# Between the stages of a four-layer image kernel: statistics kept on chip, weights prepared a stage ahead, and no product of the zero carry

**Profile.** One profiled execution on the slowest core, in us unless ns is written; L12 is line 12 of the kernel. 1 busy time (PEld: TensorE's weight loads), 2 busy tenths in 40 slices (PEclk: granted clock), 3 DMA queues, 4 the chain that ended last, 5 costly groups with the idle time before them and its releaser, 6 DMA issues. The chain is left out here.

```text
span 2727.5 us, 49628 instructions
## 1 busy us (share of the span) xinstructions
PE 2383.6 (87%) x16276; PEld 1653.6 (61%) x16276; DVE 1878.8 (69%) x3588; ACT 1646.2 (60%) x3084; POOL 1013.9 (37%) x1052
## 2 busy tenths in 40 slices
PE   4999999677747767663899999999996999999999
PEld 1333333233315555452788888888885888888887
DVE  6667756566656666668577677776766777777777
ACT  2666666455547867762777877778775333333333
POOL 1222221000014857657433333333330444444444
PEclk9999999899978988887999999999998999999999
DMA  8788755799953757657233333333333223323231
GB/s 290 235 247 245 229 159 143 283 376 372 377 163 108 270 185 261 218 174 265 108 125 138 138 135 111 123 138 138 138 112 125 97 104 115 114 105 115 100 119 54
DMA packets 283659, 481.11 MB, mean 176 GB/s; under 512 B 15922, under 2 KB 149570, under 8 KB 269250
## 3 DMA queue, kind: packets, MB, share of 16 engines
q1 hardware_dynamic: 150066, 412.71, 43.1%
q10 hardware_dynamic: 133520, 67.51, 8.9%
HBM read 292.34 MB, written 168.95 MB: 169 GB/s over the span
## 5 line engine op out<-in xcount | busy, mean ns | idle before, releaser
L1584 PE MATMUL lstm_z<-lstm_hs,lstm_wr 128*128 128x256 f32 x2048 | 485.8, 380 | 0.0
L1584 PEld LDWEIGHTS lstm_z<-lstm_hs,lstm_wr 128*128 128x128 f32 x2048 | 370.3, 191 | 42.9
L1739 POOL TENSOR_TENSOR lstm_xl<-lstm_xn,lstm_xh 128x512 f16<-128x512 f32 x128 | 176.4, 1379 | 452.0 <-ACT lstm_xh L1636 452.0
L1626 ACT ACTIVATE lstm_z<-lstm_z,lstm_bias 128x256 f32<-128x256 f32 x768 | 320.3, 442 | 25.3 <-PE lstm_z L1584 7.9
L1673 DVE TENSOR_TENSOR lstm_prod<-lstm_z,lstm_cell_gate 128x512 f32<-128x512 f32 x256 | 176.9, 691 | 218.9 <-ACT lstm_cell_gate L1626 218.9
L1578 PE MATMUL lstm_z<-lstm_xh,lstm_wh 128*128 128x256 f16 x1024 | 279.7, 273 | 13.2 <-POOL lstm_xl L1739 13.2
L1578 PE MATMUL lstm_z<-lstm_xl,lstm_wh 128*128 128x256 f16 x1024 | 279.7, 273 | 0.0
L1578 PE MATMUL lstm_z<-lstm_xh,lstm_wl 128*128 128x256 f16 x1024 | 279.7, 273 | 0.0
L544 PE MATMUL dw_gate<-dw_xe,dw_vt 128*64 128x512 f32 x512 | 242.5, 596 | 25.4 <-DMA dw_xo<-dw_xe 21.6
L544 PE MATMUL dw_gate<-dw_xo,dw_vt 128*64 128x512 f32 x512 | 242.6, 596 | 0.0
L544 PE MATMUL dw_val<-dw_xe,dw_vt 128*64 128x512 f32 x512 | 241.0, 593 | 0.0
(11 more groups left out here) (288 smaller groups left out, 6587.5 us busy)
## 6 DMA issues: line engine op xcount, KB each, us to landing
dw_xq<-in_x_quads_dram SPq DMA_DIRECT2D x32, 1152.0 KB, 8.5
tri_xin<-x SPq DMA_DIRECT2D x72, 512.0 KB, 3.7
hf<-dw_bt ACTq DMA_DIRECT2D x64, 512.0 KB, 4.5
mix_hin<-hf SPq DMA_DIRECT2D x64, 512.0 KB, 5.6
mix_xin<-in_x_mix_dram SPq DMA_DIRECT2D x64, 512.0 KB, 6.7
lstm_xin<-x SPq DMA_DIRECT2D x32, 1024.0 KB, 8.8
lstm_xres<-x SPq DMA_DIRECT2D x32, 1024.0 KB, 7.0
x<-lstm_xout SPq DMA_DIRECT2D x32, 1024.0 KB, 5.0
```

Of the source, the lines that this page charges most:

```text
L1584: return nc.tensor.matmul(z[q][r % 2][:, g * N:(g + 1) * N], wr[:, GATE_W[g], :], hs[:, q, :], start=False, stop=True, skip_group_check=True)
L1626: return nc.scalar.activation(out, z[q][s][:, g * N:(g + 1) * N], fn, bias=bc[:, GATE_W[g]:GATE_W[g] + 1], scale=DESCALE)
L1739: nc.gpsimd.tensor_tensor(xl[:, k, b, :], xn[:, b, :], xh[:, k, b, :], ALU.subtract).then_inc(xl_done, 1)
```

**Starting point.**

| what | value |
|---|---|
| median of 3 runs | 2732.57 us (2730.63 to 2734.11) |
| profiled execution, its own time / its span | 2729.18 us / 2727.5 us |
| busy: PE, DVE, ACT, POOL | 87%, 69%, 60%, 37% of the span |
| DMA, all five stages | 169 GB/s over the span |
| DMA in the part of mix from 545 to 750 us | busy in nine tenths or more, 372 to 377 GB/s |
| packets of the queue of DMA issues q10 | 133520 packets, 8.9% of 16 engines' span |
| VectorE between two tile pairs of mix, last ones | waits 1.28 us for ScalarE, then 1.28 us of statistics |

**Task.**

```python
def _gn(v, G=32, eps=1e-5):                       # statistics over a whole image and four channels
    g = v.reshape(B_, H_, W_, G, C_ // G)
    m = jnp.mean(g, axis=(1, 2, 4), keepdims=True)
    s = jnp.var(g, axis=(1, 2, 4), keepdims=True)
    return ((g - m) / jnp.sqrt(s + eps)).reshape(v.shape)

x = x + _L0_conv_ref(_gn(x), ...)                 # depthwise convolutions, gates, h @ W_out
x = x + _L1_conv_ref(_gn(x), ...)                 # triangle: g * (_ln(einsum('bikc,bkjc->bijc', a, b)) @ Wz + bz)
x = x + _L2_conv_ref(_gn(x), ...)                 # gated recurrence over the rows of an image
x = x + _L3_conv_ref(_gn(x), ...)                 # row convolution:
...
        rows = jnp.moveaxis(x, 1, 0)
        row0 = rows[0]
        def step(carry, row):
            new = row + jax.nn.relu(conv1d_same(carry, W))
            return (new, new)
        _, outs = jax.lax.scan(step, row0, rows[1:])
```

**Modification.** Two small buffers, one for the statistics of all tiles and one for mean and variance of each image, stay on chip over all stages. The stage that takes the statistics also aggregates them, image by image, and only the last image's aggregate comes behind the last tile. No statistics are stored or read back. The triangle's weights are loaded and split during mix (one small load behind each tile pair's loads, and the VectorE work in eight pieces behind eight tile pairs), with only one product and one operation left in the coefficients' block. The rowconv's weights are loaded at the start of lstm and split by GpSimd at its end. In lstm the first load is that of the input tile, four weight loads are issued by ScalarE, the weights are split in the main block, and the first tile's low parts are made in two halves. The table of the sigmoid set is loaded behind the square root in the coefficients' block. In rowconv the product of the all-zero carry for the first row is gone: the first row is a copy.

```diff
+def aggregate(nc, dve, stats, mv, b, st_done):
+    dve.wait_ge(st_done, (b + 1) * TILES)
+    nc.vector.bn_aggr(mv[:, b, :], stats[:, b * TILES:(b + 1) * TILES, :].rearrange("c t s -> c (t s)"))

 def group_norm_coefficients(...):
             def _(sp):
-                sp.dma_start(st[:, :, :], stats).then_inc(loaded, 16)
-                first_loads(sp)
+                sync_part(sp)
...
             def _(act):
+                if act_part is not None:
+                    act_part(act)
                 act.wait_ge(var_ready, 1)
                 nc.scalar.activation(t[:, 2, :], t[:, 1, :], ACT.Sqrt).then_inc(root_ready, 1)
+                act.preload_act_table_set("sigmoid_and_others")
...
-                dve.wait_ge(loaded, 16)
-                for b in range(B):
-                    last = nc.vector.bn_aggr(mv[:, b, :], st[:, b, :])
-                link(last)

 def stage_mix(...):                                     # SyncE, behind the two loads of tile pair t
+                    if 0 <= t - 2 * DEPTH < len(tri_loads):          # 29 loads
+                        dst, src = tri_loads[t - 2 * DEPTH]
+                        sp.dma_start(dst, src).then_inc(tri_in, 16)
...                                                      # ScalarE, at the end
-                act.wait_ge(st_done, B * TILES)
-                act.dma_start(stats1, st[:, :, :].rearrange("c (b t) s -> c b (t s)", b=B)).then_inc(st_stored, 16)
-                act.wait_ge(st_stored, 16)
                 for k in range(DEPTH):
                     act.wait_ge(stored[k], sent[k][-1])
...                                                      # VectorE
                     stat(t)
+                    if 0 <= t - (2 * DEPTH + len(tri_loads) + 2) < 8:
+                        tri_weights(t - (2 * DEPTH + len(tri_loads) + 2))
+                    elif t % (TILES // 2) == 4 and t > TILES // 2:
+                        aggregate(nc, dve, st, mv, t // (TILES // 2) - 1, st_done)
+                aggregate(nc, dve, st, mv, B - 1, st_done)

 def stage_triangle(...):
-            with nc.Block() as block:                    # the block of 29 weights' loads, 11 linked DVE steps
...                                                      # and two moves of the bias, all of it gone
+        def bias_sum(pe, pm): ...                        # one product, in the coefficients' block
...
+                for b in range(B - 1):                   # VectorE, ahead of the last loop
+                    aggregate(nc, dve, st, mv, b, st_done)

 def stage_lstm(...):
         def first_loads(sp):
+            sp.dma_start(xin[:, 0, :, :], x2_t[:, :, 0:TILE]).then_inc(x_in[0], 16)
             for g in range(GATES):
-                sp.dma_start(w32[:, g, :], wx[g]).then_inc(w_in, 16)
                 sp.dma_start(w32[:, GATES + g, :], wm[g]).then_inc(w_in, 16)
                 sp.dma_start(bc[:, g:g + 1], bias[g].rearrange("a h -> h a")).then_inc(w_in, 16)
...                                                      # TensorE
+                pe.wait_ge(setup, 1)
+                pe.wait_ge(xl_done, HALF)
+                x_part(0, 0, 0)
                 pe.wait_ge(xl_done, B)
-                x_part(0, 0, 0)
                 tile(0, 0, first=True)
...                                                      # GpSimd
+                first_tile()                             # norm 2, split 2, norm 2, split 2
...
+                conv_weights()                           # behind its last tile

 def stage_rowconv(...):
+        def zero_carry(pool):                            # six memsets, in the coefficients' block
-                row(None)
                 row(1)
...                                                      # VectorE, first row
+                        if first and k == 0 and r == 0:
+                            dve.wait_ge(row_ready, B)
+                            nc.vector.tensor_copy(new[:, s, :, :, 0], rows[:, :, :, 0]).then_inc(even_new, 1)
+                            nc.vector.tensor_copy(new[:, s, :, :, 1], rows[:, :, :, 1]).then_inc(odd_new, 1)
```

More of the change, by code:

```diff
@@ L83, in group_norm_coefficients @@
         pm = own.ps("gn_pm", [C, 512])
-        loaded, group_ready, moments, averaged, var_ready, root_ready, step = (
-            n.sem(f"gn_{x}") for x in ("loaded", "group_ready", "moments", "averaged", "var_ready", "root_ready", "step"))
+        group_ready, moments, averaged, var_ready, root_ready, step = (
+            n.sem(f"gn_{x}") for x in ("group_ready", "moments", "averaged", "var_ready", "root_ready", "step"))
         with nc.Block() as block:
@@ L125, in _ @@
                 nc.vector.tensor_tensor(mom[:, 1, :], t[:, 0, :], mv[:, :, 1], ALU.add).then_inc(moments, 1)
+                if dve_part is not None:
+                    dve_part(dve)
                 dve.wait_ge(averaged, 1)
@@ L367, in _, with tri_weights, step @@
                 link(nc.vector.tensor_scalar(u, t, 1.0 / S0, None, ALU.mult))
+                def tri_weights(part):
+                    def step(ins):
+                        ins.then_inc(tri_step, 1)
+                    if part == 0:
+                        step(nc.vector.memset(tri.pbias[:, :, :], 0.0))
+                        dve.wait_ge(tri_in, 16 * len(tri_loads))
+                        step(nc.vector.tensor_scalar(bh[:, :, :], b32[:, :, :], SW, None, ALU.mult))
+                        nc.vector.tensor_scalar(tri.gh[:, :], g32[:, :], SW, None, ALU.mult)
+                        nc.vector.tensor_scalar(tri.ph[:, :, :], p32[:, :, :], SW, None, ALU.mult)
+                        dve.wait_ge(tri_step, 2)
+                        step(nc.vector.scalar_tensor_tensor(bl[:, :, :], b32[:, :, :], SW, bh[:, :, :],
+                                                            ALU.mult, ALU.subtract))
+                        dve.wait_ge(tri_step, 3)
+                    elif part == 1:
+                        nc.vector.scalar_tensor_tensor(tri.gl[:, :], g32[:, :], SW, tri.gh[:, :],
+                                                       ALU.mult, ALU.subtract)
+                        nc.vector.scalar_tensor_tensor(tri.pl[:, :, :], p32[:, :, :], SW, tri.ph[:, :, :],
+                                                       ALU.mult, ALU.subtract)
+                        dve.wait_ge(tri_made, 3)
+                    elif part < 6:
+                        for j in (2 * (part - 2), 2 * (part - 2) + 1):
+                            last = nc.vector.tensor_scalar(blk[:, j, :], wz_rep[:, :], lng[:, 0:1], mask[:, j:j + 1],
+                                                           ALU.mult, ALU.mult)
+                        if part == 5:
+                            step(last)
+                            dve.wait_ge(tri_step, 4)
+                    elif part == 6:
+                        step(nc.vector.tensor_scalar(tri.zh[:, :, :], blk[:, :, :], SW, None, ALU.mult))
+                        dve.wait_ge(tri_step, 5)
+                    else:
+                        nc.vector.scalar_tensor_tensor(tri.zl[:, :, :], blk[:, :, :], SW, tri.zh[:, :, :],
+                                                       ALU.mult, ALU.subtract)
                 for t in range(NP):
@@ L781, in slot_tile, with __init__, stage_triangle @@
     return halves_of(v[:, k, :])[:, :, u * TILE // 2:(u + 1) * TILE // 2]
-def stage_triangle(nc, x1, stats1, wa, ba, wb, bb, ln_g, ln_b, wg, bg, wz, bz, x2, stats2):
+class TriangleWeights:
+    def __init__(self, n, wa, ba, wb, bb, ln_g, ln_b, wg, bg, wz, bz):
+        self.wa, self.ba, self.wb, self.bb, self.ln_g, self.ln_b = wa, ba, wb, bb, ln_g, ln_b
+        self.wg, self.bg, self.wz, self.bz = wg, bg, wz, bz
+        self.ident = n.sb("ident", [P, P])
+        self.gh = n.sb("gh", [C, C], F16)
+        self.gl = n.sb("gl", [C, C], F16)
+        self.ph = n.sb("ph", [C, 2, 2 * CI], F16)
+        self.pl = n.sb("pl", [C, 2, 2 * CI], F16)
+        self.pbias = n.sb("pbias", [P, 2, 2 * CI], F16)
+        self.prow = n.sb("prow", [P, P], F16)
+        self.zh = n.sb("zh", [P, JB, C], F16)
+        self.zl = n.sb("zl", [P, JB, C], F16)
+        self.bgc = n.sb("bg", [C, 1])
+        self.bzc = n.sb("bz", [C, 1])
+        self.wz32 = n.sb("wz32", [CI, C])
+        self.lnb = n.sb("lnb", [CI, 1])
+        self.bzi = n.sb("bzi", [C, 1])
+def stage_triangle(nc, x1, tri, x2, st, mv):
     n = Names(nc, "tri")
@@ new lines, in stage_triangle, with dram_tiles, first_loads, bias_sum @@
+        bias_summed = n.sem("bias_summed")
+        def dram_tiles(v, i, k):
+            rows = halves_of(v[:, bass.ds(i * (4 * TILE), 4 * TILE)])
+            return rows[:, :, k * TILE:(k + 1) * TILE]
+        def first_loads(sp):
+            for k in range(2):
+                sp.dma_start(halves_of(xin[:, k, :]), dram_tiles(x1, 0, k)).then_inc(x_in[k], 16)
+        def bias_sum(pe, pm):
+            nc.tensor.matmul(pm[:, 256:257], tri.wz32[:, :], tri.lnb[:, :], start=True, stop=True
+                             ).then_inc(bias_summed, 1)
```

(87 more changed lines are left out.)

283 lines of the change are left out of this document (98 added, 185 removed).

**Estimate beforehand.** Only latency, one chain of transfers, small VectorE steps and barriers, was taken to bound the stage boundaries. Gains of 40 us, less about 2 us in mix and 1 to 2 us, gave net 37 us: 2696 us, 2684 to 2708 us 8 times in 10.

**Outcome.** Change in run time: -1.3%.

| | before | after |
|---|---|---|
| median | 2732.2 us (2730.63 to 2734.11, 4 runs) | 2695.25 us (2693.48 to 2701.29, 4 runs) |
| ratio, 95% interval | | 0.9874 (0.9858 to 0.989) |
| profiled execution / span | 2729.18 / 2727.5 us | 2701.29 / 2699.6 us |

The change made the kernel 37 us faster, 1.3%.

A forecast was written before the change was run, and what follows sets the result against it.

The forecast's parts named there:

- 18.5, 10.5 and 11 us: Gains forecast at the boundaries mix to triangle, triangle to lstm and lstm to rowconv, together 40 us.
- a cold TensorE: Start of rowconv: TensorE starts cold on real rows instead of on the zero carry, about 2.5 us lost.
- Its 9.5 us: Mix to triangle, time remaining: last tile stores 3.5, coefficients 3.4, group matrix 1.4 us, and a barrier.
- the coefficients were to end the chain: Lstm to rowconv: stores 3, coefficients 5, barrier 0.5, normalisation 3 and copies 0.8 us remain of 25.6 us.
- 17 us were to remain: Triangle to lstm, of 27.5 us: landing stores 2.5, issuing loads 6.5, first tile's parts 7.5 us, and a barrier.
- aggregates in the recurrence and GpSimd's weight work: Given back: aggregates inside the recurrence and GpSimd's weight work beside VectorE, 1 to 2 us.
- 2 us for the small loads: Given back in mix, where the DMA engines are nearly full: about 2 us for the small loads.
- The fear: Mix: 29 small loads each hold their tile pair back 1.4 us; stage loses 40 us, kernel takes some 2736 us.

**Why the prediction was right.**

The prediction was 2696 us, and 2695.25 us were measured: 37 us less than the kernel before, ratio 0.9874 (0.9858 to 0.989).

**The main cause.** The kernel is faster because its three stage boundaries are shorter: 28.1, 32.9 and 25.7 us before, 8.4, 24.6 and 11.3 us now, 42.4 us less in the traces, of which lstm, rowconv and mix give some back. Between two stages no engine is the bottleneck; one chain of waits is. At the first boundary the triangle's weights count most: with their 29 loads and their block alone put back between mix and triangle, the boundary grew by 18.3 us (to 26.7 us) and the time by about 18 us (2712.64 us). With the store, the read and the aggregates of the statistics alone put back, the boundaries grew by 6.9, 3.4 and 6.2 us and the time went to 2716.44 us, 21 to 23 us more. What the new order of loads and the weights in lstm, the rowconv weights' block and the earlier load of the sigmoid table gained was not measured part by part; at the third boundary the statistics and the zero carry together explain 9 to 10 of the 14.4 us.

**Each boundary as a chain with a sum.** The prediction took what remains at each boundary from durations of the old trace, and not only what goes. It had the gains at 18.5, 10.5 and 11 us, the last net of 2.5 us for a cold TensorE. Measured to the same events: 19.7, 8.8 and 11.8 us (14.4 less 2.6). The first was right for the right reason: 8.4 us remain, 3.0 us for the stores, 4.8 us of coefficients with the group matrix in view, and a barrier. Its 9.5 us were 1.1 us too many because its terms (3.5, 3.4 and 1.4 us) leave 1.2 us for a barrier of about 0.5 us. At the third the coefficients were to end the chain; it was the transfer of the input that did, 0.84 us later, without making the sum worse.

**The size that was off at the second boundary.** 17 us were to remain up to the first recurrent product, and 18.7 us did: landing the stores took 3.2 us instead of 2.5, issuing the loads 7.1 instead of 6.5, making the first tile's parts 8.4 instead of 7.5. The prediction had kept the old durations; but the weights are now split on VectorE while GpSimd makes these parts, and the two engines hold each other up. The two splits take 1.37 and 1.52 us instead of 0.41 and 0.69, GpSimd's second pair of normalisations 1.95 instead of 1.52.

**The zero carry.** The prediction said that the removal of the product of the all-zero carry would cost a cold TensorE on real rows, about 2.5 us. With the product alone put back, the boundary grew by 2.7 us and the rows got the same 2.7 us back (first two carries 4.7 us apart instead of 7.5). The time was 2697.4 us, no different within its noise. So this part of the change was worth nothing in the trace, for two reasons that cancel what it saved: the product had mostly run beside ScalarE's normalisation, and it had brought the granted clock from 0.50 to 1.00 before the first real row. The Trainium skill ("TensorE: Matmul & The Clock Gate", "What's actually happening") says that the array stands at 1.2 GHz when idle and goes to 2.4 GHz once busy. The trace agrees, with 21 matmuls in 4 us at 0.51 and 38 at 1.00; leading work without a result is then not pure waste.

**The step that was mis-sized: what GpSimd costs beside VectorE.** The prediction gave aggregates in the recurrence and GpSimd's weight work together 1 to 2 us. Lstm became 4.3 us longer, in other executions up to 7.1 us. With the four operations left out by which GpSimd splits the rowconv's weights, it was 776.1 us against 775.4 us before, and what is left over stood there before the first aggregate came. So the aggregates cost nothing and GpSimd's work 3.9 us; the other 0.4 us lie at the start of the stage. A VectorE operation of 0.42 us took 3.55 us, until GpSimd's product of 3.39 us was over, and the recurrence runs through VectorE. TensorE stood still for 3.2 us behind it. In three of six executions with this work the granted clock fell to 0.50 after that, eight products took 3.78 us instead of 1.99, and the price was 6.6 to 6.8 us. The prediction's 1 to 2 us held neither the whole wait nor the clock.

The Trainium skill ("SBUF — State Buffer", "Who interferes with whom") states that a VectorE instruction with two SBUF inputs and a GpSimd instruction that reads SBUF exclude each other for the whole instruction, and that one with a single SBUF input doesn't contend, unless it runs in one of the modes that use both of VectorE's port pairs. The trace agrees: the sum and the residual, with both inputs in SBUF, were held up, and the product with one input in PSUM kept its 0.69 us beside GpSimd. A TENSOR_SCALAR with one SBUF input, the first of lstm's two splits, was held up as well, 1.37 us instead of 0.41, so one input alone is no safe sign.

**Mix.** The prediction gave 2 us for the small loads in the nearly full DMA stream, and feared 1.4 us for each of the 29. The fear is refuted: with each load issued twice, mix took 275.3 us in the trace and the kernel 2699.56 us, 4 to 7 us more where 40 us were feared. In the profiled executions mix was 7.3 us longer after the change, but the kernel without the loads took 2696.41 us, no less than with them. A price of 0 to some 7 us fits the times. The prediction's 2 us lies in it; it was not shown.

**Why the total hit although terms missed.** 1.2 us too little at the first boundary and 0.8 at the third stand against 1.7 too much at the second and at least 2.3 us too little given back in lstm. These terms leave some 36 us before mix takes anything, and the interval of the ratio is 30 to 39 us. So the sum was sound to a few us, and that it came within 0.8 us is luck.

**Parts don't add up.** Without the change's other parts, the statistics on chip gained 1.3, 3.3 and 7.3 us at the three boundaries and 13 us of time (2716.3 us). At the first boundary, the coefficients were ready 5.7 us earlier in their block and then waited for 31 loads in SyncE's queue, 0.3 to 0.5 us each, and for the weights' block. With these gone, the same step is worth 6.9 us there. All of the change but the statistics gained 12.8 us there, both together 19.7 us, 5.6 us more than the two gains alone. Judged alone, a step can look nearly useless because another chain beside it is longer.

**What to carry to other kernels.**

Write each stage boundary down as parallel chains (coefficients, issue queue, weights, last stores) with their ends from the timeline; only the longest one pays, and shortening it is worth just its distance to the next. Loads and weight work for the next stage belong into the stage before: the first boundary gained 18.3 us by it, and the nearly full DMA stream of mix took the 29 small loads at a price that the times can't tell from nothing (7 us at most). Before handing work to an idle GpSimd, look at what VectorE reads at that time: operations with both inputs in SBUF, and here one TENSOR_SCALAR with a single one, stood still for as long as GpSimd's instruction lasted. If TensorE waits behind them, the granted clock can fall as well: the price was 3.9 us without and 6.6 us with that here. Shorter GpSimd instructions, or a stretch in which VectorE is off the chain, should cost less; neither was tried.

**What the runs showed of the hardware.**

- One BATCH_NORM_AGGREGATE of 128 x 192 numbers takes 1.02 us alone, and four in a row 3.66 us.
- In the kernel before, issuing one small load took 0.29 to 0.43 us of SyncE's queue, with no order by size (0.1 to 64 KB); 29 of them and two of the input kept a block open for 13.7 us, longer than the chain of 13 small VectorE steps with a product and a root in it (4.8 us with the change).
- With the last tile stores still to land, the next block started 2.6 to 3.2 us behind the last statistics in the changed kernel; nothing here made this part shorter.
- The same idle time of TensorE, 3.2 us in lstm, was followed by a granted clock of 0.50 in three executions and left it at 1.00 in three others. The fall cost 2.7 us.
- Undoing the statistics' part raised the time by 21 to 23 us, known to some 6 us, while the boundaries account for 16.5 us. The fall of the clock in lstm was in its profiled execution too; what else is in the rest stays open.
